# A first tile table from 30 chunks' counts, five expert tiles among the last chunk's finishing steps, 71 tiles instead of 72, zero fills among the tiles

**Profiler page.** One profiled execution on the slowest core, in us unless ns is written; L12 is line 12 of the kernel. 1 busy time (PEld: TensorE's weight loads), 2 busy tenths in 40 slices (PEclk: granted clock), 3 DMA queues, 4 the chain that ended last, 5 costly groups with the idle time before them and its releaser, 6 DMA issues.

```text
span 2836.2 us, 48476 instructions
## 1 busy us (share of the span) xinstructions
PE 2515.6 (89%) x15232; PEld 2200.4 (78%) x15232; DVE 2229.7 (79%) x4890; ACT 2030.7 (72%) x4675; POOL 2237.1 (79%) x1354
## 2 busy tenths in 40 slices
PE   7788888888888898988898888889887699999998
PEld 4777877777777788877787777778776488888887
DVE  2999999999999999999999999999996233333332
ACT  2888888888888888888888888888884133333332
POOL 1999999999999999999999999999994133333333
PEclk9899999999999999999999999999996899999999
DMA  4222222222222222222222322222220588888886
GB/s 177 76 82 88 79 80 87 79 80 104 88 83 82 95 79 87 87 79 80 87 80 83 105 83 83 84 94 80 87 80 15 158 199 200 202 201 202 201 200 153
DMA packets 138181, 309.62 MB, mean 109 GB/s; under 512 B 15040, under 2 KB 79680, under 8 KB 137792
## 3 DMA queue, kind: packets, MB, share of 16 engines
q1 hardware_dynamic: 110848, 270.03, 30.7%
q0 software_dynamic: 27072, 36.46, 6.5%
HBM read 258.42 MB, written 48.01 MB: 108 GB/s over the span
## 4 chain that ended last, share of the span: by engine, by line
PE 40%; DVE 34%; ACT 14%; issue 9%; DMA 1%; POOL 1%; DVEq 0%; SPq 0%; POOLq 0%; ACTq 0%
PE bank L667 13%; DVE bank L1248 13%; PE bank L685 9%; DVE room L1248 8%; PE bank L552 7%; DVE room L1257 6%; ACT room L798 6%; ACT bank L814 4%; PE bank L600 3%; PE bank L616 2%; PE bank L530 2%; PE bank L589 1%; PE bank L563 1%; PE bank L723 1%; ACT bank L856 1%
## 5 line engine op out<-in xcount | busy, mean ns | idle before, releaser
L1036 POOL TENSOR_TENSOR room<-dtu,b_all 128x1024 f32<-128x1024 f32 x512 | 1205.7, 2375 | 18.3 <-DVE dtu L1425 13.9
L798 ACT ACTIVATE room<-room,neg_a 128x256 f32<-128x256 f32 x2048 | 868.0, 497 | 0.8 <-DVE room L1214 0.8
L814 ACT ACTIVATE bank<-room,eps_col 128x512 f32<-128x512 f32 x1024 | 695.0, 682 | 234.7 <-DVE carry L1262 163.6
L600 PE MATMUL bank<-ident,room 128*128 128x128 f32 x4096 | 558.0, 284 | 169.3 <-POOL room L1025 85.6
L600 PEld LDWEIGHTS bank<-ident,room 128*128 128x128 f32 x4096 | 484.9, 146 | 225.6 <-POOL room L1025 95.1
L1248 DVE TENSOR_TENSOR_SCAN bank<-room,carry,bank 128x256 f32<-128x256 f32 x864 | 578.0, 734 | 20.6 <-ACT bank L814 20.1
L1025 POOL TENSOR_TENSOR room<-room,c_all 128x1024 f32<-128x1024 f32 x224 | 533.0, 2379 | 46.3 <-issue 28.8
L1162 POOL DMA_INDIRECT out<-room,ids x144 | 223.9, 1555 | 408.5 <-ACT room L996 183.7
L1327 DVE SCALAR_TENSOR_TENSOR hid<-hid,bank 128x256 f32<-128x256 f32 (+1 forms) x312 | 130.2, 417 | 420.3 <-ACT hid L909 374.5
L1248 DVE TENSOR_TENSOR_SCAN room<-room,carry,bank 128x256 f32<-128x256 f32 x672 | 448.2, 726 | 11.1 <-ACT bank L814 10.5
L552 PE MATMUL bank<-xnT,w_conv 128*128 128x256 f32 x3072 | 404.6, 288 | 7.0 <-ACT xnT L837 5.5
(11 more groups left out here) (150 smaller groups left out, 2948.3 us busy)
## 6 DMA issues: line engine op xcount, KB each, us to landing
b_all<-b_scratch SPq DMA_DIRECT2D x128, 512.0 KB, 4.0
c_all<-b_scratch SPq DMA_DIRECT2D x128, 512.0 KB, 5.2
room<-in_wgu SPq DMA_DIRECT2D x72, 704.0 KB, 5.8
room<-in_wd SPq DMA_DIRECT2D x72, 384.0 KB
room<-x_by_expert SPq DMA_DIRECT2D x72, 260.0 KB
x_in<-in_x SPq DMA_DIRECT2D x32, 256.0 KB, 6.0
x<-in_x SPq DMA_DIRECT2D x32, 256.0 KB, 2.7
out<-x SPq DMA_DIRECT2D x32, 256.0 KB, 4.3
```

The costliest lines, as they stand in the source:

```text
L600: last = mm(tr_bank[k][:, b * P:(b + 1) * P], v[n % VRING][:, b, k * P:(k + 1) * P], ident[:, :], is_transpose=True, start=False, stop=(n ...
L798: last = af(da[n % RING][:, b, :], dt[c.par][:, b, :], ACT.Exp, scale=neg_a[:, b, n:n + 1])
L814: af(v_slot(c, n, h)[:, :], v[n % VRING][:, 2 * h:2 * h + 2, :].rearrange("p b t -> p (b t)"), ACT.Identity, bias=eps_col[:, 0:1]).then_in ...
L1036: nc.gpsimd.tensor_tensor(out=v[n % VRING][:, :, :], in0=dtu[:, :, :], in1=row, op=ALU.mult) \
```

**Timings so far.**

- time, median of 3 runs: 2837.96 us (2835.63 to 2843.24)
- profiled execution: its own time: 2837.99 us
- span of the profile: 2836.2 us
- TensorE (PE) busy: 2515.6 us, 89%
- VectorE (DVE) busy: 2229.7 us, 79%
- ScalarE (ACT) busy: 2030.7 us, 72%
- GpSimd (POOL) busy: 2237.1 us, 79%
- DMA, mean: 109 GB/s

**Task.**

```python
logits = jnp.einsum('th,eh->te', x, gate_w)            # 8 experts
probs = jax.nn.softmax(logits.astype(jnp.float32), axis=-1)
topk_w, topk_i = jax.lax.top_k(probs, K)               # K = 2
topk_w = topk_w / jnp.sum(topk_w, axis=-1, keepdims=True)
combine = jnp.sum(jax.nn.one_hot(topk_i, E, dtype=topk_w.dtype) * topk_w[..., None], axis=1)
...
eo = jnp.einsum('eti,eih->eth', jax.nn.silu(g) * u, w_down)   # hidden size 352
out = jnp.einsum('te,eth->th', combine, eo)
sg = jax.nn.sigmoid(jnp.einsum('th,oh->to', x, shared_gate_w))
so = jax.nn.silu(x @ sw_gate) * (x @ sw_up) @ sw_down
out = out + sg * so
```

**Patch.** A first table, for 53 tiles, is computed on VectorE in slot 13 of the last chunk's scan, from the counts of the first 30 chunks: it holds only tiles that those counts fill wholly (53 is the least number that any split over the experts leaves). The first five tiles are put between the steps of the last chunk's finish, in slots 2, 4, 7, 9 and 10 of the body call that no longer scans. A second table, of 18 tiles, follows the last finish. The tiles number 71 in all. The eight zero fills are issued one by one behind the weight loads of tiles 5 to 12, and tile 53's load waits for them and for the last scatters. Tiles get semaphores of their own, hidden activations in room that the scan's buffers leave, and two banks for their transposes in place of one.

```diff
-TILES = TOK * PICKS // TILE + EXPERTS
+TILES = TOK * PICKS // TILE + EXPERTS - 1
+SURE = -(-((CHUNKS - 2) * TC * PICKS - EXPERTS * (TILE - 1)) // TILE)
+LATE_TILES = TILES - SURE
+TILE_AT = [2, 4, 7, 9, 10]
...
-            for pos in range(4):
-                body.tile(Chunk(0, pos), False)
-            for t in range(4, TILES):
+            for t in range(len(TILE_AT), TILES):
                 body.tile(c0.plus(t), t == TILES - 1)
 
-        def counted(t):
-
-            return Chunk(t.quad + CHUNKS // 4, t.pos)
+        def tile_at(scan, slot):
+            return Chunk(0, 0).plus(TILE_AT.index(slot)) if not scan and slot in TILE_AT else None
...
+                    if scan and scan.index == CHUNKS - 1:
+                        sp.wait_ge(tab_ready, 1)
+                        for i in range(2):
+                            sp.wait_ge(scat_done[i], (CHUNKS // 2 - 1) * PICKS * NT * 16 + 16)
+                        sp.wait_ge(tr_ready, LAST.index * NS + 13)
+                        self.load_tokens(Chunk(0, 0))
+                    if not scan:
+                        for t in range(len(TILE_AT)):
+                            self.tile(Chunk(0, 0).plus(t), False)
 
                 def before_tiles(self):
                     store(LAST)
-                    sp.wait_ge(tab_ready, 1)
-                    for e in range(EXPERTS):
-                        row = sp.value_load(tab_zero[0:1, e:e + 1], min_val=0, max_val=XG_ROWS - TILE)
-                        sp.dma_start(xg_rows(row), zeros[:, :, :]).then_inc(zero_done, 16)
-
-                    sp.wait_ge(zero_done, 16 * EXPERTS)
-                    for i in range(2):
-                        sp.wait_ge(scat_done[i], CHUNKS // 2 * PICKS * NT * 16 + 16)
-
-                    self.load_tokens(Chunk(0, 0))
+                    sp.wait_ge(zero_ready, 1)
+
+                def fill(self, e):
+                    row = sp.value_load(tab_zero[0:1, e:e + 1], min_val=0, max_val=XG_ROWS - TILE)
+                    sp.dma_start(xg_rows(row), zeros[:, :, :]).then_inc(zero_done, 16)
 
                 def load_tokens(self, t):
-                    row = sp.value_load(tab[0:1, 1, bass.ds(t.index, 1)], min_val=0, max_val=XG_ROWS - TILE)
-
-                    sp_wait(o_ready, POST_USES * CHUNKS + t.index - 1)
+                    if t.index == SURE:
+                        sp.wait_ge(zero_done, 16 * EXPERTS)
+                        for i in range(2):
+                            sp.wait_ge(scat_done[i], CHUNKS // 2 * PICKS * NT * 16 + 16)
+                        sp.wait_ge(late_tab_ready, 1)
+                    entry = tab[0:1, 1, t.index:t.index + 1] if t.index < SURE else \
+                        tab_late[0:1, 1, t.index - SURE:t.index - SURE + 1]
+                    row = sp.value_load(entry, min_val=0, max_val=XG_ROWS - TILE)
+
+                    sp_wait(t_tr_ready, t.index - 1)
                     sp_wait(ids_ready, t.index - 1)
                     sp.dma_start(xt[t.par], xg_rows(row)).then_inc(xt_loaded[t.par], 16)
 
                 def tile(self, t, last):
-                    e = sp.value_load(tab[0:1, 0, bass.ds(t.index, 1)], min_val=0, max_val=EXPERTS)
-
-                    sp_wait(gu_ready, (counted(t).index - 1) * UNITS)
+                    entry = tab[0:1, 0, t.index:t.index + 1] if t.index < SURE else \
+                        tab_late[0:1, 0, t.index - SURE:t.index - SURE + 1]
+                    e = sp.value_load(entry, min_val=0, max_val=EXPERTS)
+
+                    sp_wait(t_gu_ready, (t.index - 1) * UNITS)
                     sp.dma_start(t_gu[t.par], wgu[bass.ds(e, 1), :, :, :].rearrange("a p k n -> (a p) k n")) \
                       .then_inc(gu_loaded[t.par], 16)
                     if not last:
                         self.load_tokens(t.plus(1))
 
-                    sp_wait(dn_ready, counted(t).index + HEAD)
+                    sp_wait(t_dn_ready, t.index - 1)
                     sp.dma_start(t_dn[t.par], wd[bass.ds(e, 1), :, :, :].rearrange("a p k n -> (a p) k n")) \
                       .then_inc(dn_loaded[t.par], 16)
+                    if len(TILE_AT) <= t.index < len(TILE_AT) + EXPERTS:
+                        self.fill(t.index - len(TILE_AT))
...
             def tile_transpose(t):
                 pe.wait_ge(xt_loaded[t.par], t.pair * 16 + 16)
-                pe.wait_ge(o_free, CHUNKS * POST_USES + t.index + HEAD)
-                transposes(o_bank, [xt[t.par][:, k, b * P:(b + 1) * P] for b in range(KM) for k in range(NT)]) \
-                    .then_inc(o_ready, 1)
+                pe.wait_ge(y_ready, CHUNKS * NT)
+                wait(pe, t_tr_free, t.index - 1)
+                transposes(tr_bank[t.par], [xt[t.par][:, k, b * P:(b + 1) * P] for b in range(KM) for k in range(NT)]) \
+                    .then_inc(t_tr_ready, 1)
+
+            def tile_gate_up(t, u):
+                wait(pe, t_h_ready, t.index * UNITS + u - 1)
+                gate_up(t_gu_bank(t, u), u, t_gu[t.par], xtT[t.par]).then_inc(t_gu_ready, 1)
+
+            def tile_down(t):
+                pe.wait_ge(dn_loaded[t.par], t.pair * 16 + 16)
+                pe.wait_ge(t_h_ready, (t.index + 1) * UNITS)
+                wait(pe, t_dn_free, t.index)
+                down(t_dn_bank, t_hid[t.par], t_dn[t.par]).then_inc(t_dn_ready, 1)
...
+                        if not scan and slot == 1:
+                            tile_transpose(Chunk(0, 0))
+                        t = tile_at(scan, slot)
+                        if t:
+                            self.tile(t, False)
 
                 def before_tiles(self):
                     shared_down(LAST)
-                    tile_transpose(Chunk(0, 0))
 
                 def tile(self, t, last):
-                    c = counted(t)
-
-                    pe.wait_ge(o_free, CHUNKS * POST_USES + t.index + 1 + HEAD)
+                    pe.wait_ge(t_tr_free, t.index + 1)
                     pe.wait_ge(gu_loaded[t.par], t.pair * 16 + 16)
-                    gate_up(c, 0, t_gu[t.par], xtT[t.par], True)
+                    tile_gate_up(t, 0)
                     if not last:
                         tile_transpose(t.plus(1))
-                    gate_up(c, 1, t_gu[t.par], xtT[t.par], True)
-                    if not (t.fixed() and t.index == 0):
-                        self.tile_down(t.plus(-1))
-                    gate_up(c, 2, t_gu[t.par], xtT[t.par], True)
+                    tile_gate_up(t, 1)
+                    if t.index:
+                        tile_down(t.plus(-1))
+                    tile_gate_up(t, 2)
                     if last:
-                        self.tile_down(t)
-
-                def tile_down(self, t):
-                    pe.wait_ge(dn_loaded[t.par], t.pair * 16 + 16)
-                    down(counted(t), t_dn[t.par], True)
+                        tile_down(t)
...
+                    if t.index == 0:
+                        for i in range(2):
+                            pool.wait_ge(x1_stored[i], 16 * (CHUNKS // 2 - 1) + 16)
+                    if t.index == SURE:
+                        for i in range(2):
+                            pool.wait_ge(x1_stored[i], 16 * (CHUNKS // 2) + 16)
+                        pool.wait_ge(dump_zero, 16 * NT)
...
+            class Tables:
+
+
+                def __init__(self):
+                    self.done = 1
+
+                def did(self, ins):
+                    self.done += 1
                     ins.then_inc(table_step, 1)
+                    dve.wait_ge(table_step, self.done)
+
+                def tiles_of(self, out, rows, shift, op):
+                    full = [P, EXPERTS, TOK // TILE]
+                    did = self.did
+                    did(vec_e.tensor_tensor(out=n_tok[:, :], in0=rows[:, :], in1=first_row[:, :], op=ALU.subtract))
+                    did(vec_e.tensor_scalar(out=t_row[:, 0:TOK // TILE], in0=step_f[:, 0:TOK // TILE],
+                                            scalar1=float(TILE), scalar2=float(shift), op0=ALU.mult, op1=ALU.add))
+                    did(vec_e.tensor_tensor(
+                        out=n_gt[:, :, :], in0=n_tok[:, :].unsqueeze(2).to_broadcast(full),
+                        in1=t_row[:, 0:TOK // TILE].unsqueeze(1).to_broadcast(full), op=op))
+                    did(vec_e.tensor_reduce(out[:, :], n_gt[:, :, :], AX.X, ALU.add))
+
+                def running(self, out, counts):
+                    self.did(vec_e.tensor_tensor_scan(out[:, :], ones[:, 0:EXPERTS], counts[:, :], 0.0, ALU.mult,
+                                                      ALU.add))
+
+                def entries(self, table, count, ends, weights, ready):
...
+                def sure(self):
+
+                    dve.wait_ge(table_step, 1)
+                    self.tiles_of(n_full, sure_base, TILE, ALU.is_ge)
+                    self.running(done_incl, n_full)
+                    self.entries(tab, SURE, done_incl, n_full, tab_ready)
+
+                def rest(self):
+
+                    did = self.did
```

(104 more changed lines are left out.)

127 lines of the change are left out of this document (71 added, 56 removed).

**Outcome.** The kernel now needs 0.61% less time.

The changed kernel takes 2822.43 us (median of 6 runs, 2821.0 to 2825.81) against 2840.6 us before (6 runs, 2835.63 to 2844.2): ratio 0.9939, 95% interval 0.9926 to 0.9952, that is 0.6% or 17.3 us less (13.6 to 21.0); the two medians by themselves lie 18.2 us apart. The forecast was 2814 us. The profiled execution took 2822.5 us, with a span of 2820.8 us; before it was 2836.2 us.

A forecast was written before the change was run, and what follows sets the result against it. TensorE was taken to bound the tile stage and nothing the passage into it; -43 + 6 + 6 + 7 + 3 + 1 = -20, with 4 us for a higher clock -24, gave 2814 us, range 2801 to 2827.

The forecast's parts named there:

- one tile less: Tile stage: 71 tiles in place of 72 remove one tile's TensorE time, 8.2 us.
- idle TensorE in the passage of the kernel before: Between 2170 and 2230 us, TensorE's 35 us of idling go, as tiles now stand ready there.
- first table in the last scan: In the last scan, where VectorE is the limit, the moved table adds 6 us.
- wait for tile 0's weights: Before the first tile: weights asked for only once chunk 30 is mixed and stored; TensorE waits about 6 us.
- other waits up to the end of the finish: In the last finish: steps behind a tile wait for its gating, 1.5 us at four or five places, 7 us.
- low clock, high clock: In the passage: first tiles lose about 3 us to a low clock; the finish's matmuls gain 4 us at a higher one.
- zero fills: Among the tiles: eight fills raise the DMA share from 0.81 to 0.95, costing 1 us.
- steady tiles: Tile stage, 2400 to 2600 us: TensorE busy 200 of 200 us with 975 matmuls, 8.2 us a tile.
- The late table: After the last finish: the late table hides mostly behind tile 5; no size given.
- slower case: Early tiles at low clock (22 us more), fills delaying loads 10 us, finish waiting 10 us longer: 2848 us.

The follow-up runs named there:

- the changed kernel's second profile: The changed kernel run and profiled once more with nothing altered: 2824.2 us, ratio 0.9944 against the kernel before; last scan transposes to end 645.9 us.

**Why the prediction was right in its direction and range, and where its terms were off.**

The forecast was 2814 us, in a range of 2801 to 2827 us, with 0.89 for faster. The kernel came out at 2822.43 us, 17.3 us faster where 24 were expected. Direction and range were right, the reason only in part.

The main cause of the gain is that the tile table and the eight zero fills no longer stand between the last finishing step and the first tile, and that one tile of 8.2 us fell away. In the kernel before, the table took 6.5 us (from 2204.8 to 2211.3 us) and the fills 12 us more, until the last had landed; tile 0's rows were asked for only then, and TensorE stood idle for 23.1 us:

```profile
2220.28 2.96 DMA x_by_expert<-zeros
...
2226.98 1.12 PE L530 MATMUL bank<-ident,room 128*128 128x128 f32 x4 [23.11 <-DMA room<-x_by_expert]
```

With the new tables, the late fills and 71 tiles, but all tiles behind the finish, TensorE waits 6.86 us there, and the kernel took 2817.3 us. So these parts of the change give the whole gain, and more. How it divides between table and fills is read from the chain of waits; no run moved one without the other. The forecast expected more than this: by its own terms the five early tiles were worth some 6 us (9.1 us of idle TensorE filled and 4 us by a higher clock, less 7 us of waits). As built they lost 4.6 us by the trace (3.5 us by the changed kernel's second profile), through waits in the queues of SyncE and GpSimd that it had partly left out.

By the trace, the time from the scan's last eight transposes to the end of the span fell from 670.3 to 647.0 us. The terms of the forecast beside what the two traces show, in us:

| term | forecast | measured |
|---|---|---|
| one tile less | -8.2 | -8.2 |
| idle TensorE in the passage of the kernel before | -35.1 | -36.7 |
| first table in the last scan | +6 | +6.0, and +0.8 for the copy of its counts |
| wait for tile 0's weights | +6 | +4.95 |
| other waits up to the end of the finish | +7 | +9.8 (0.34, 6.31, 1.73, 1.42) |
| wait for tile 5's weights | none | +6.64 |
| low clock, high clock | +3, -4 | about 0 |
| zero fills | +1 | none seen |
| sum | -24.3 | -16.7 |

The sum of 16.7 us stands against 17.3 us by the ratio and 15.4 us by the spans. One term that was missing, 6.64 us, makes most of the difference; that the others, off by up to 2.8 us each, cancelled to about 1 us was luck.

- That steady tiles are bound by TensorE at 8.2 us each was right: both profiles have 975 matmuls in 200 us with no idle time. With 71 tiles and nothing else changed the old kernel took 9.9 us less (6.5 to 13.3).
- That the first table costs its length, 6 us, was right: alone in the old kernel it made the last scan end 6.1 us later by the trace (22.1 us from the last copy of the counts to the last transposes, 16.0 us without it), and nothing came back.
- That TensorE would wait about 6 us for tile 0's weights, asked for only behind chunk 30's store, was right: 4.95 us. With these weights asked for in the scan, the time from the last transposes to the end was 5.8 us shorter.
- That finishing steps would wait for a tile's gating, 1.5 us at four or five places and 7 us in all, had the wrong shape. Only one step waited so, 1.73 us (0.42 us before); the waits of 0.34 and 1.42 us stand in kernels with no tile among the steps too. The large one, 6.31 us, had another cause: GpSimd sent tile 0's rows (two indirect DMAs of 1.6 us, behind a wait for tile 0's result) before it took the root of the last chunk's norm, whose input had been ready for 9 us. With the send moved behind the root this wait was 1.45 us and the kernel 6.7 us shorter by the trace. The forecast named the tile's gating, and not GpSimd's order.
- The step that failed is one that was not there: the sum had no term for tile 5. Its weights are asked for by SyncE behind the last chunk's store, and the store waits for the last mix, so TensorE stood still for 6.64 us just after the five early tiles. The same order had been seen for tile 0. With tile 5's loads ahead of the store the kernel took 2815.4 us, 8.4 us less by the trace. The Trainium skill, "DMA: Bandwidth & Descriptors", section "Anatomy of one DMA — SWDGE (gpsimd) path", says that a semaphore wait of a DMA happens on the sequencer that issues it, before dispatch; the trace agrees for SyncE: the store is issued at 2256.16 us and the weights' load behind it at 2257.38 us, though the buffer was free from about 2233.6 us.
- The late table was expected to hide mostly behind tile 5, and it did while tile 5 waited for its weights; with those early, 1.25 us of it showed.
- The low clock was expected to cost the tiles 3 us and a higher one to give the finish 4 us. Both came, and they cancel: from the last transposes to the end TensorE's busy time fell from 622.8 to 614.3 us, which is the one tile. The shared expert's 24 matmuls went from 8.0 to 5.45 us. But the eight matmuls of a tile behind each gap of 5 to 7 us ran at a granted clock of 0.50, that is 1.2 GHz: 3.75, 3.62 and 3.75 us, and 1.89 us elsewhere at 2.4 GHz. The kernel before has one such group, behind its one long gap. So a gap costs more than its length. Each of three edits (tile 5's loads ahead of the last store, GpSimd's send behind the root, tile 0's weights asked for in the scan) took 2.5 to 4.5 us of idle time away and gave, by the changed kernel's two profiles, 1.4 to 3.9 us beyond that. The Trainium skill, "TensorE: Matmul & The Clock Gate", section "Part 1: The HAM clock gate", calls the slow clock the default, which activity lifts; the granted clock here agrees: with all three edits it is 1.00 from 2180 to 2230 us, where no gap is above 2.2 us, and in the changed kernel 0.83, with gaps of 5 to 6 us.
- The zero fills were put at 1 us, and nothing of that can be seen: with no tiles in the finish and the fills among the first tiles the DMA share was 0.93 from 2260 to 2290 us, and TensorE was busy 30 of 30 us.
- The forecast's slower case, 2848 us, doesn't follow from its own terms: 22, 10 and 10 us on top of a sum of -24 us come to 2852 to 2856 us.
- What the five interleaved tiles can give: with the three edits together, the time from the last transposes to the end is 12.3 us shorter than in the best kernel without interleaving that was run (tile 0's weights early there too, but its tile 1's rows still 4.17 us late). That version took 2808.3 and 2805.3 us in two sets of runs, 1.1 to 1.2% faster than the kernel before and 18.9 us faster than the changed kernel on the same chip.

**What to carry to other kernels.**

When work is put between the steps of a latency-bound chain (short steps on several engines, each waiting for the one before), write out for every engine, the DMA issuer and GpSimd too, what now stands ahead of each step of the chain and ahead of each load of the inserted work; one send or one store at the head of an in-order queue costs as much as the gap one meant to fill. Look at both ends of the inserted stretch: the first item after it needs its loads as early as the first item in it. A table that must be ready early costs its full length if it is computed on the engine that bounds the stage: 6 us here. And judge the parts of a change by a run without each: here the work taken off the path gave the gain, and the interleaving, which the change was built around, lost some of it until three queue orders were mended.

**What the runs showed that I had not expected.**

A filled gap can be worth more than its length: taking away 6.64 us and 6.31 - 1.45 = 4.9 us of waiting gave 8.4 and 6.7 us, and the first of the two brought up two small waits of 1.25 and 1.45 us besides. TensorE's next eight matmuls then ran in 1.9 us and not in 3.6 to 3.75 us. And the copy of eight counts per partition in slot 10 of the last scan, where the same kernel's next copy of eight counts takes 0.15 us, took 0.86 us there and 0.42 to 0.87 us over the kernels; why was not looked into.
